# A conditioned feed-forward layer on one core: x's second half by blocks of times, tile 1's exponents ahead of tile 0's sum, the first half's sums inside the last gate/up product

## The diff under test

It does four things.

- x comes in another layout, [half, block of 128 times, row, batch group, time]. Half 0 is still one load. Half 1 is two loads of 256 KB, one for each block of times; between them stands the load of tile 1's gate and up columns, and tile 1's down columns are a load of their own. `condition` waits for each block of times by itself.
- Tile 1's gate and up exponents (`power(1, 0, GU)`) stand ahead of tile 0's `add_big`, and the rests of h stand together behind tile 0's `take_big`. ScalarE's big number for tile 1 stands ahead of half 1's h. Of half 1's four blocks of `cond_bd`, ScalarE now places one, GpSimd two and VectorE one.
- The pieces of weights between the steps are in another order: exponents earlier, and tile 1's down columns as a piece of their own.
- At the end, the sums of step 9, which complete half 0, stand between the two pieces of step 11's gate/up product, block after block; those of steps 10 and 11 follow, the two blocks of times side by side. VectorE finishes block 1 of half 0 and GpSimd block 0; the last quarter is finished and stored in two pieces of 256 tokens.

The diff, cut to its core:

```diff
-        x_sb = sb("x_sb", [P, G, T])
+        x_sb = sb("x_sb", [P, HALVES, KC, GH, P])
...
-        BIGS = ((0, 0, GU), (1, 0, WCOL), (0, GU, WCOL)) + tuple((i, 0, WCOL) for i in range(2, IC))
+        BIGS = ((0, 0, GU), (1, 0, GU), (0, GU, WCOL), (2, 0, WCOL), (1, GU, WCOL)) + tuple((i, 0, WCOL) for i in range(3, IC))
         DVE_PIECES = ((0, 0, GU), (0, GU, WCOL), (2, 0, WCOL), (1, GU, WCOL)) + tuple((i, 0, WCOL) for i in range(3, IC))
         POOL_PIECES = ((1, 0, GU // 2), (1, GU // 2, GU))
 
-        ACT_BLOCKS = ((0, 1), (0, 1))
-        POOL_BLOCKS = ((), (2, 3))
-        DVE_BLOCKS = ((2, 3), ())
+        ACT_BLOCKS = ((0, 1), (0,))
+        POOL_BLOCKS = ((), (1, 2))
+        DVE_BLOCKS = ((2, 3), (3,))
...
-            def load_x(n):
-                sp.dma_start(x_sb[:, n * GH:(n + 1) * GH], x[n]).then_inc(x_ld[n], 16)
+            def load_x(k):
+                sp.dma_start(x_sb[:, 1, k], x[1, k]).then_inc(x_ld[1][k], 16)
+
+            def load_gate_up(i):
+                sp.dma_start(w_in[:, i, 0:GU], weights[i, :, 0:GU]).then_inc(w_ld[i], 16)
+
+            def load_down(i):
+                sp.dma_start(w_in[:, i, GU:WCOL], weights[i, :, GU:WCOL]).then_inc(w_down_ld[i], 16)
 
             def load_w(i):
                 sp.dma_start(w_in[:, i], weights[i]).then_inc(w_ld[i], 16)
 
             sp.dma_start(const_in[:], consts).then_inc(const_ld, 16)
+            sp.dma_start(x_sb[:, 0], x[0].rearrange("k p g t -> p k g t")).then_inc(x_ld[0][0], 16)
+            load_gate_up(0)
             load_x(0)
-            sp.dma_start(w_in[:, 0, 0:GU], weights[0, :, 0:GU]).then_inc(w_ld[0], 16)
+            load_gate_up(1)
             load_x(1)
-            load_w(1)
-            sp.dma_start(w_in[:, 0, GU:WCOL], weights[0, :, GU:WCOL]).then_inc(w_down_ld, 16)
-            for i in range(2, IC):
+            load_down(0)
+            load_w(2)
+            load_down(1)
+            for i in range(3, IC):
...
             sp.wait_ge(res_dve, 1)
+            store(1, 0, TOK)
+            sp.wait_ge(res_pool, 1)
             store(0, 0, TOK)
             sp.wait_ge(res_dve, 2)
             store(0, TOK, 2 * TOK)
-            sp.wait_ge(res_dve, 3)
-            store(1, TOK, 2 * TOK)
-            sp.wait_ge(stored, 16 * 4)
+            sp.wait_ge(res_dve, 4)
+            store(1, TOK + TOK // 2, 2 * TOK)
+            sp.wait_ge(stored, 16 * 5)
...
             big(0)
             high_of_h(0, 1)
+            big(1)
             high_of_h(1, 0)
             high_of_h(1, 1)
-            big(1)
...
             for s in range(STEPS - 1):
                 silu_of(s)
                 if s == 0:
+                    round_of(s)
                     big(2)
-                elif s == 3:
-                    big(4)
+                    continue
+                if s <= 3:
+                    big(s + 2)
+                elif s in (5, 6):
+                    big(s + 1)
                 round_of(s)
-                if s == 1:
-                    big(3)
-                elif s in (4, 5):
-                    big(s + 1)
-
+
+            s = STEPS - 1
+            silu_of(s, 0, PIECES[0])
+
+            act.wait_ge(y0_made, 1)
+            nc.scalar.activation(y_sc[:], acc[:, 0], ACT.Copy, scale=down_col[:, 0:1]).then_inc(y_scaled, 1)
+            silu_of(s, 1, PIECES[1])
             for q in range(LAST):
-                silu_of(STEPS - 1, q, PIECES[q])
-            for q in range(LAST):
-                round_of(STEPS - 1, q, PIECES[q])
-
-
-            act.wait_ge(y0_made, 2)
-            nc.scalar.activation(y_sc[:], acc[:, 1], ACT.Copy, scale=down_col[:, 1:2]).then_inc(y_scaled, 1)
-            act.wait_ge(res_pool, 1)
-            act.dma_start(out_rows[:, 1, 0:TOK], res[:, 1, 0]).then_inc(stored, 16)
+                round_of(s, q, PIECES[q])
+            act.wait_ge(res_dve, 3)
+            act.dma_start(out_rows[:, 1, TOK:TOK + TOK // 2], res[:, 1, 1, 0:TOK // 2]).then_inc(stored, 16)
...
-            nc.gpsimd.tensor_tensor(res[:, 1, 0], y_sc[:], x_tok[:, 1, 0], ALU.add).then_inc(res_pool, 1)
+            nc.gpsimd.tensor_tensor(res[:, 0, 0], y_sc[:], x_tok[:, 0, 0], ALU.add).then_inc(res_pool, 1)
...
             power(0, 0, GU)
-            rest_of_h(0, 0)
+            dve.wait_ge(tree_level[1], BITS)
+            for j in DVE_BLOCKS[1]:
+                nc.vector.tensor_copy(*block_of(1, j)).then_inc(cond_placed[1], 1)
+            power(1, 0, GU)
             add_big(0)
             take_big(0)
-            power(1)
-            rest_of_h(0, 1)
-            rest_of_h(1, 0)
-            rest_of_h(1, 1)
-            power(0, GU, WCOL)
+            for n in range(HALVES):
+                for k in range(KC):
+                    rest_of_h(n, k)
...
                 fuse_of(s)
                 if s == 0:
-                    add_big(1)
+                    power(0, GU, WCOL)
+                    power(2)
                 elif s == 1:
-                    power(2)
+                    add_big(2)
                 elif s == 2:
-                    take_big(2)
+                    add_big(3)
                     power(3)
                 elif s == 3:
                     add_big(4)
...
                     add_big(5)
                 elif s == 6:
                     add_big(6)
-                elif s == STEPS - 2:
-                    dve.wait_ge(x_tok_ld, 16)
-                    dve.wait_ge(y0_made, 1)
-                    finish(0, 0)
                 rest_of(s)
                 if s == 0:
+                    add_big(1)
                     take_big(1)
                 elif s == 1:
-                    add_big(2)
+                    power(1, GU, WCOL)
+                    take_big(2)
                 elif s == 2:
-                    add_big(3)
                     take_big(3)
                 elif s == 3:
                     take_big(4)
...
                 elif s == 6:
                     take_big(6)
 
+            s = STEPS - 1
+            fuse_of(s, 0, PIECES[0])
+            dve.wait_ge(x_tok_ld, 16)
+            dve.wait_ge(y0_made, 2)
+            finish(0, 1)
+            fuse_of(s, 1, PIECES[1])
             for q in range(LAST):
-                fuse_of(STEPS - 1, q, PIECES[q])
-            for q in range(LAST):
-                rest_of(STEPS - 1, q, PIECES[q])
-            for b in range(TB):
-                dve.wait_ge(y1_made, b + 1)
-                finish(1, b)
+                rest_of(s, q, PIECES[q])
+            dve.wait_ge(y1_made, 1)
+            finish(1, 0)
+            dve.wait_ge(y1_made, 2)
+            for cols in PIECES:
+                finish(1, 1, cols)
...
             def condition(n):
                 pe.wait_ge(cond_placed[n], J)
-                pe.wait_ge(x_ld[n], 16)
                 for k in range(KC):
+                    if k < len(x_ld[n]):
+                        pe.wait_ge(x_ld[n][k], 16)
                     for g in range(GH):
                         last = nc.tensor.matmul(acc[:, KC * n + k, g * P:(g + 1) * P],
-                                                x_sb[:, n * GH + g, k * P:(k + 1) * P], cond_bd[:, n * GH + g],
+                                                x_sb[:, n, k, g], cond_bd[:, n * GH + g],
                                                 start=False, stop=(g == GH - 1), skip_group_check=True)
                     last.then_inc(h_made, 1)
...
             for i in (IC - 2, IC - 1):
                 wait_quant(pe, i, GU)
-            down_times(s - 2, 0).then_inc(y0_made, 1)
+            gate_up(s, 0, PIECES[0])
+            pe.wait_ge(f_hi_made, s - 1)
+            pe.wait_ge(f_lo_made, s - 1)
+            for b in range(TB):
+                down_block(s - 2, 0, b)
+                down_block(s - 2, 1, b).then_inc(y0_made, 1)
+            gate_up(s, 1, PIECES[1])
+            for v, part_made in enumerate((f_hi_made, f_lo_made)):
+                pe.wait_ge(part_made, s)
+                for b in range(TB):
+                    down_block(s - 1, v, b)
             for q in range(LAST):
-                gate_up(s, q, PIECES[q])
-            down_times(s - 2, 1).then_inc(y0_made, 1)
-            down_times(s - 1, 0)
-            pe.wait_ge(f_hi_made, s + 1)
-            down_block(s, 0, 0, PIECES[0])
-            pe.wait_ge(f_lo_made, s + 1)
-            down_block(s, 1, 0, PIECES[0])
-            pe.wait_ge(f_hi_made, s + 2)
-            down_block(s, 0, 0, PIECES[1])
-            down_times(s - 1, 1)
-            pe.wait_ge(f_lo_made, s + 2)
-            down_block(s, 1, 0, PIECES[1]).then_inc(y1_made, 1)
-            for v in range(2):
-                last = down_block(s, v, 1)
-            last.then_inc(y1_made, 1)
+                pe.wait_ge(f_hi_made, s + q + 1)
+                for b in range(TB):
+                    down_block(s, 0, b, PIECES[q])
+                pe.wait_ge(f_lo_made, s + q + 1)
+                for b in range(TB):
+                    last = down_block(s, 1, b, PIECES[q])
+                    if q == LAST - 1:
```

(4 more changed lines are left out.)

21 lines of the change are left out of this document (8 added, 13 removed).

## What the kernel has to compute

```python
w = cond_weights[subjects]; b = fside[subjects]
h = einsum('bct,bcd->bdt', x, w) + b[:, :, None]      # 32 batches x 32 rows = 1024 tokens, 256 times
q = lambda w: w.astype(float8_e4m3fn).astype(float32)
gate = silu((h @ q(gate_w)) * gate_scale)              # 256 -> 768
up   = (h @ q(up_w)) * up_scale                        # 256 -> 768
out  = x + ((gate * up) @ q(down_w)) * down_scale      # 768 -> 256
```

## Where the time went without the edit

| What | Value |
|---|---|
| median of 3 runs (lowest, highest) | 52.3 us (52.09, 52.34) |
| the profiled execution | 51.97 us |
| its span, first to last instruction | 50.2 us |
| TensorE's matmuls busy | 43.2 us (86%) |
| TensorE's weight loads busy | 32.5 us (65%) |
| VectorE busy | 39.8 us (79%) |
| ScalarE busy | 26.9 us (54%) |
| GpSimd busy | 7.8 us (16%) |
| mean granted clock of TensorE | 0.98 |

### One profiled run, no edit

How to read it: one execution, slowest core, us unless ns; L and a number is a source line. 1 busy time by engine, 2 the same in 40 slices (tenths; PEclk the granted TensorE clock), 3 DMA queues, 4 the chain that set the end, 5 groups by cost and what they waited for, 6 DMA issues and landing times.

```text
span 50.2 us, 667 instructions
## 1 busy us (share of the span) xinstructions
PE 43.2 (86%) x199; PEld 32.5 (65%) x199; DVE 39.8 (79%) x73; ACT 26.9 (54%) x45; POOL 7.8 (16%) x17
## 2 busy tenths in 40 slices
PE   2995799999999999499999999999999989997000
PEld 1330497978786886287787887887878849963000
DVE  2739898699999889999998799999476497976500
ACT  0953429977790591973609669270837548680000
POOL 3039704003991000000000000000000000008100
PEclk9999999999999999999999999999999999999965
DMA  0599999999940000000000000000000000410393
GB/s 0 124 313 320 331 353 400 416 411 417 411 196 0 0 0 0 0 13 0 0 0 0 0 7 0 0 0 0 0 0 0 0 0 0 149 67 0 121 385 121
DMA packets 2435, 5.71 MB, mean 114 GB/s; under 512 B 384, under 2 KB 640, under 8 KB 2432
## 3 DMA queue, kind: packets, MB, share of 16 engines
q1 hardware_dynamic: 2144, 5.40, 29.5%
q10 hardware_dynamic: 288, 0.28, 1.6%
HBM read 4.63 MB, written 1.05 MB: 113 GB/s over the span
## 4 chain that ended last, share of the span: by engine, by line
PE 46%; DVE 28%; ACT 9%; DMA 5%; issue 4%; DVEq 1%
PE gu L539 26%; PE acc L547 17%; DVE fuse L430 6%; DMA const_in<-in_consts_dram 5%; DVE w_in L354 4%; DVE w_q L360 4%; DVE h_lo L411 4%; DVE f_lo L438 4%; ACT w_big L229 3%; DVE gu L398 3%; PE acc L512 2%; ACT f_hi L271 2%; DVE res L443 1%; DVE w_big L348 1%; DVEq L71 1%
## 5 line engine op out<-in xcount | busy, mean ns | idle before, releaser
L539 PE MATMUL gu<-h_hi,w_q 128*128 128x512 f32 (+1 forms) x52 | 15.3, 382 | 0.8 <-DVE w_q L360 0.7
L539 PE MATMUL gu<-h_lo,w_q 128*128 128x512 f32 (+1 forms) x52 | 15.1, 377 | 0.0
L271 ACT CAST f_hi<-fuse 128x512 fp32r<-128x512 f32 (+1 forms) x13 | 7.7, 589 | 12.5 <-DVE fuse L430 12.5
L539 PEld LDWEIGHTS gu<-h_hi,w_q 128*128 128x128 f32 x52 | 9.3, 188 | 3.5 <-issue 1.1
L438 DVE TENSOR_TENSOR f_lo<-fuse,f_hi 128x512 fp32r<-128x512 f32 (+1 forms) x13 | 9.0, 689 | 2.7 <-ACT f_hi L271 1.8
L539 PEld LDWEIGHTS gu<-h_lo,w_q 128*128 128x128 f32 x52 | 9.5, 188 | 2.0
L430 DVE SCALAR_TENSOR_TENSOR fuse<-gu,const_in,silu 128x512 f32<-128x512 f32 (+1 forms) x13 | 9.2, 706 | 0.5 <-issue 0.3
L264 ACT ACTIVATE silu<-gu,const_in 128x512 f32<-128x512 f32 (+1 forms) x13 | 8.4, 648 | 0.8 <-PE gu L539 0.8
L547 PE MATMUL acc<-f_hi,w_q 128*128 128x512 f32 (+1 forms) x25 | 8.1, 388 | 0.1
L547 PE MATMUL acc<-f_lo,w_q 128*128 128x512 f32 (+1 forms) x25 | 8.1, 391 | 0.0
L354 DVE TENSOR_TENSOR w_in<-w_in,w_big 128x768 f32<-128x768 f32 (+2 forms) x7 | 5.8, 830 | 0.7 <-ACT w_big L229 0.6
(11 more groups left out here) (36 smaller groups left out, 23.3 us busy)
## 6 DMA issues: line engine op xcount, KB each, us to landing
w_in<-in_weights_dram SPq DMA_DIRECT2D x5, 384.0 KB, 7.0
x_sb<-in_x_dram SPq DMA_DIRECT2D x2, 512.0 KB, 4.8
x_tok<-in_x_by_time_dram SPq DMA_DIRECT2D x1, 1024.0 KB, 9.4
out_dram<-res SPq DMA_DIRECT2D x3, 256.0 KB, 2.4
w_in<-in_weights_dram SPq DMA_DIRECT2D x1, 256.0 KB, 4.4
out_dram<-res ACTq DMA_DIRECT2D x1, 256.0 KB, 2.6
const_in<-in_consts_dram SPq DMA_DIRECT2D x1, 151.0 KB, 2.3
w_in<-in_weights_dram SPq DMA_DIRECT2D x1, 128.0 KB, 6.1
```

What stands on the lines that cost most here:

```text
L271: nc.scalar.copy(f_hi[:, s % SLOTS, cols], fuse[:, s % SLOTS, cols]).then_inc(f_hi_made, 1)
L539: last = nc.tensor.matmul(gu[:, (s + q) % 2, part, cols], w_q[:, i, col:col + P], h[:, n, k, cols], start=(v == 0 and k == 0), stop=(v == ...
```

## Expected

VectorE was taken to bound the kernel to about 21 us, TensorE after. Gains 0.2 + 0.95 + 0.15 + 0.6 = 1.9 off 51.97 give 50.1, plus 0.3 for the median: 50.4 us, range 49.7 to 51.6 (0.8).

## Timing with the edit

Faster: a run takes 3.6% less time than it did.

The changed kernel takes 50.3 us (median of 4 runs, 50.14 to 50.48) against 52.2 for the kernel before (median of 4, 52.09 to 52.34): a ratio of 0.964 (95% interval 0.959 to 0.969). The prediction was 50.4.

The account below looks back on a forecast made before the run.

Parts of the forecast that it names:

- The sum: Whole kernel: gains of head, tiles 0 to 2, end and last store add to 1.9 us.
- the end's compute: TensorE's last sums and VectorE's finishes: gain 0.15 us, between −0.3 (a rest late for its sums) and 0.4.
- The head: Up to the first gate/up load: start at about 10.4 instead of 10.61, gain 0.2 us.
- tile 0's sum waits for a load: Sign at the head: if this wait appears, the prediction is wrong.
- That bound: Head: gain at most 0.28 us, since half 1's `condition` loads end at 10.33.
- Tiles 0 to 2 on VectorE: First gate/up load to step 5: nearly all of 1.03 us lost is regained, gain 0.95, bounds 0 and 1.03.
- the allowance of 0.08: Tiles 0 to 2: 0.08 us left off the 1.03 for the tight spot, 11.06 against 11.07.
- the 1.01 us of collisions: VectorE beside GpSimd on tile 1: an add and a rest run 0.48 and 0.53 us too long; should go.
- The last store: End of last finish to end of span: smaller store, less issued ahead; gain 0.6 us, between 0 and 0.7.
- VectorE is no longer the bound: Answers the rival that VectorE stays the bound to step 5: 50.9 us, or 51.3 with almost none; chance 0.2.
- The worse head: Rival: VectorE's copy and exponents hold GpSimd's copies, half 1's `condition` up to 0.87 later; 51.2 us, chance 0.12.
- The slower case: Rival: tile 1's gate/up load lands late, each us costing a us; landing at 10.8 gives 52.8 us, chance 0.05.

Follow-up runs that it names:

- e10: The changed kernel run once more, unedited: 50.00 us, ratio 0.961 to the kernel before.
- e4: The kernel before with GpSimd's four tile 1 instructions cut to 8 columns and tile 1's matmuls reading tile 0's rounded weights: 51.42 us, ratio 0.984.
- e3: The changed kernel with the whole end of the kernel before (sums, finishes and stores): 50.31 us, ratio 0.964.
- e11: The changed kernel with the whole old end, run again beside the unedited changed kernel on one chip: 50.48 us, ratio 0.969.
- e6: The changed kernel with the last quarter finished in one instruction of 512 tokens and stored in one 256 KB store: 50.11 us, ratio 0.962.
- e9: The changed kernel with tile 1's gate/up load behind both x blocks, tile 0's down columns and all of tile 2: 51.38 us, ratio 0.983.

## Review

### Why the prediction was right

- **The sum.** 1.9 was forecast and 1.80 came. Three of four terms are within 0.1 of the forecast; the end's compute has the wrong sign. The time lies where it was put, and not on a rival's place. Part of the closeness is luck: in the profiled execution of the changed kernel TensorE's clock rose later than in that of before (last section) and a load came late, which held back the head by 0.2, and the end's compute came out 0.24 short; the same kernel took 50.0 in e10.
- **The head, 0.2: right in size in the first profile, too small by itself, thin in cover.** Gate/up starts at 10.42, where 10.4 was worked out. The text said that the prediction is wrong if tile 0's sum waits for a load. In the profile VectorE did wait for one, 0.21 us ahead of tile 1's exponents, since those columns landed 5.8 us after an issue at 2.6 and not at 7.9. It cost nothing there: the exponents end at 8.46 + 0.43 = 8.89, and ScalarE's big number, for which the sum waits anyhow, at 8.20 + 0.72 = 8.92. Of a cover of 0.24 us, 0.21 was used, and the cover came from the late `h_hi` (7.52): in e10 the exponents end at 8.18 + 0.49 = 8.67 and the big number at 7.93 + 0.72 = 8.65, so that none is left. With the start of e10, h of half 0 as early as before (7.24, 7.26), the head gains 0.39, more than the 0.28 that the text gave as the most. That bound was the end of the loads of half 1's `condition`, put at 10.33; in e10 they are over at 8.44 + 1.86 = 10.30, and gate/up's loads start at 10.22, ahead of it.
- **Tiles 0 to 2 on VectorE, 0.95: the size right, the credit wrong.** Tile 1's down columns stand 21.05 + 0.42 − 10.42 = 11.05 after the first gate/up load (11.06 forecast), tile 2's `w_q` 18.12 + 0.95 − 10.42 = 8.65 (8.65). TensorE waits nowhere to an effect, and the allowance of 0.08 was not needed: 12.01 is the floor of 3.60 + 8.40. The count of VectorE's instructions was a count of the new order, and so it held (sixteen instructions overlap fifteen times and not fourteen, which is 0.08). But the text gave the gain to the collisions, "so the 1.01 us of collisions should go". e4 shows that without them 0.59 comes back, and that the order gives the other 0.43, since 0.42 of the collisions lay under the wait for `f_hi`. The step that failed is adding up the excess of two instructions without asking what the second waits for otherwise.
- **The end's compute, 0.15: wrong.** It measured −0.09. The term that was too small is TensorE's, 4.6 + 0.3 = 4.9 from the end of step 8's loads to the last result. It took 44.39 − 39.19 = 5.20. The loads of step 8 end 16.76 after step 5 in both kernels, and the finishes take 1.54 where 1.55 was forecast, so these 0.3 are the whole miss. About half of them lie in the last sums, 1.99 in the chain where 0.93 + 0.92 = 1.85 was counted; TensorE's loads wait there 0.17 for `f_lo`, at 43.50. The text had such a late rest in its lower bound. The other half is the time around the matmuls, 0.46 (39.19 to 39.63, and 44.37 to 44.39) where 0.3 was put.

The text also took the 0.54 ahead of step 9's sums for a gain of the new order. In the chain of the kernel before, which the text read as TensorE's from 21 us on, VectorE is back at this place:

```profile
38.05 0.60 DVE f_lo L438
```

e3 and e11 show that the 0.54 were mostly VectorE's lateness from the steps ahead: with the old end they shrink to 0.1 by themselves, and 0.37 comes back. Against that, the new order puts all three finishes behind the last sum, 0.46 more. The text named this price and set it off against a gain that an earlier VectorE brought anyway.

- **The last store, 0.6: right in size (0.68), half right in cause.** The text gave two reasons, 128 instead of 256 KB and less issued shortly ahead. e6 takes away the first; the second fits all profiles here and was not tested by itself.
- **The rivals.** VectorE is no longer the bound, though the reserve is nothing: the sums of step 2 load at 21.52, 0.05 behind the end of their `w_q`. The worse head did not come: GpSimd's two copies take 0.64 beside VectorE's copy and exponents, where they took 0.65, and half 1's `condition` loads at 8.53. The slower case needs a landing at 10.3, 1.9 later than the changed kernel's 8.4; e9 shows its price.
